# A mixture-of-experts layer: the routed experts' last projection as three F32R products

**Trace summary.** The page is one execution under the profiler, slowest core; times in us unless marked ns, Lnnn a source line. Parts: engine busy times, 40 slices in busy tenths (PEclk is TensorE's granted clock), DMA queues, the critical chain, the costliest instruction groups (busy, mean ns, idle before and its releaser), DMA issues.

```text
span 322.8 us, 5744 instructions
## 1 busy us (share of the span) xinstructions
PE 240.9 (75%) x1412; PEld 187.2 (58%) x1412; DVE 187.8 (58%) x739; ACT 153.9 (48%) x350; POOL 178.7 (55%) x208
## 2 busy tenths in 40 slices
PE   6758998888899998860499999999999999700000
PEld 5556767575676866650377777777777777500000
DVE  3696796767778677641145555555555455307980
ACT  1112684546666685520345555555555555300374
POOL 3274137577777667666025665555564655616761
PEclk9997997979999999776589999999999999955555
DMA  6970111021221212213332233222332311059524
GB/s 198 323 278 2 32 32 45 26 66 35 83 66 52 74 56 65 70 50 117 84 75 74 73 79 82 79 82 65 88 79 74 87 50 35 27 148 302 135 65 130
DMA packets 39341, 28.90 MB, mean 90 GB/s; under 512 B 4349, under 2 KB 35966, under 8 KB 39312
## 3 DMA queue, kind: packets, MB, share of 16 engines
q1 hardware_dynamic: 34992, 20.09, 22.5%
q0 software_dynamic: 4320, 8.47, 8.1%
HBM read 14.89 MB, written 12.01 MB: 83 GB/s over the span
## 4 chain that ended last, share of the span: by engine, by line
PE 37%; issue 9%; POOL 8%; ACT 2%; DVE 2%; DMA 1%; POOLq 1%; SPq 0%; ACTq 0%; DVEq 0%
PE bank L1045 12%; PE bank L1025 5%; PE bank L1027 5%; PE bank L1026 5%; PE bank L1034 4%; PE bank L1005 3%; POOL ys_dram L370 2%; POOL xs_dram L318 2%; POOL base L378 2%; POOL rstd L383 1%; ACT x_all L492 1%; DMA xs_dram<-rows,pos 1%; PE bank L921 1%; DMA xin<-xs_dram 1%; PE bank L923 1%
## 5 line engine op out<-in xcount | busy, mean ns | idle before, releaser
L370 POOL DMA_INDIRECT ys_dram<-ysb,xin x71 | 69.4, 978 | 62.1 <-DVE ysb L774 39.9
L318 POOL DMA_INDIRECT xs_dram<-rows,pos x64 | 62.0, 968 | 26.2 <-issue 17.5
L768 DVE TENSOR_TENSOR hid_r<-bank,silu_r 128x256 f32<-128x256 f32 x71 | 30.1, 424 | 52.0 <-ACT silu_r L473 52.0
L1045 PEld LDWEIGHTS bank<-w_raw,hT 128*128 128x128 f32 x284 | 37.6, 192 | 26.0 <-issue 25.8
L1045 PE MATMUL bank<-w_raw,hT 128*128 x284 | 50.5, 301 | 1.5 <-ACT hT L408 1.5
L473 ACT ACTIVATE silu_r<-bank 128x256 f32<-128x256 f32 x71 | 27.2, 384 | 21.0 <-PE bank L1027 21.0
L408 ACT ACTIVATE hT<-bank 128x256 f32<-128x256 f32 x71 | 27.2, 383 | 20.2 <-PE bank L1034 20.1
L1025 PE MATMUL bank<-w_hi,xt_hi 128*128 x71 | 35.4, 498 | 1.1 <-DVE xt_lo L761 1.1
L295 POOL TENSOR_TENSOR rstd<-vareps,neg_half 128x4 f32<-128x4 f32 x16 | 16.4, 1028 | 33.5 <-DVE vareps L515 24.4
L467 ACT ACTIVATE xt_hi<-bank 128x256 fp32r<-128x256 f32 x36 | 13.8, 385 | 33.6 <-PE bank L1005 22.8
L1027 PE MATMUL bank<-w_lo,xt_hi 128*128 x71 | 28.8, 405 | 0.0
(11 more groups left out here) (152 smaller groups left out, 509.6 us busy)
## 6 DMA issues: line engine op xcount, KB each, us to landing
xin<-xs_dram SPq DMA_DIRECT2D x71, 65.0 KB, 1.9
rows<-ys_dram SPq DMA_DIRECT2D x16, 256.0 KB, 5.2
w_raw<-experts_in SPq DMA_DIRECT2D x9, 384.0 KB, 7.0
x_all<-x_in SPq DMA_DIRECT2D x8, 256.0 KB, 6.0
rows<-rows SPq DMA_DIRECT2D x8, 256.0 KB, 2.8
out<-x_all SPq DMA_DIRECT2D x8, 256.0 KB, 2.3
ys_dram<-ysb,xin POOLq DMA_INDIRECT x71, 2.5
xs_dram<-rows,pos POOLq DMA_INDIRECT x64, 2.3
```

Source lines behind the costliest of these rows:

```text
L318: pool.indirect_dma_start(xs_dram[:, :], bass.IndirectOffsetOnAxis(pos[a % 2][:, c, k:k + 1], 0), rows[k][:, g, :], None).then_inc(rows_st ...
L370: pool.indirect_dma_start(ys_dram[:, :], bass.IndirectOffsetOnAxis(xin[j % XR][:, IDX:IDX + 1].bitcast(U32), 0), ysb[j % YR][:, :], None, ...
L768: dve.tensor_tensor(hid_r[j % 2][:, :], r_gu[j % 3][:, H:GU], silu_r[j % 2][:, :], ALU.mult).then_inc(rhid_done, 1)
L1045: last = pe.matmul(r_y[j % 2][:, 0:D], hT[j % 2][:, h * P:(h + 1) * P], wd, start=h == 0, stop=h == HH - 1)
```

**Starting point.**

| what | value |
|---|---|
| median of three runs | 324.93 us |
| the profiled execution's own time | 324.89 us |
| its span in the profile | 322.8 us |
| mean granted TensorE clock | 0.887 of full |
| TensorE (PE) busy over the span | 240.9 us, 75% |
| PE busy between 200 and 250 us, in the routed tiles | 50.00 of 50.00 us |
| VectorE, ScalarE busy in the same 50 us | 26.77, 27.16 us |
| down projection, line 1045: PE instructions | 284, four per tile |

**Computes.**

```python
logits = xf @ w_router.T                       # 8 experts
topw, topi = top_k(softmax(logits), 2)         # two experts for each token
topw = topw / sum(topw)
h1 = silu(xf @ Wg[e].T)                        # 128 -> 256
h2 = xf @ Wu[e].T                              # 128 -> 256
eo = (h1 * h2) @ Wd[e].T                       # 256 -> 128, the last projection
routed = sum over the two experts of topw * eo
x = layernorm(x + routed + shared_expert)
```

**Modification.** The down weights of the eight routed experts are split into hi and lo as well, so each split covers 768 columns of an expert instead of 512. The transposed hidden values are split too: ScalarE writes the hi part where it copied them before, VectorE the lo part. Each half of the projection is now three F32R products. The multiplication with the routing weight moves from VectorE to ScalarE, and the projection and the weighting come one tile later. The buffers xin, silu_r, hid_r and ysb lie in w_raw, over the raw weights of the routed experts, and the first load of a tile waits for the last split.

```diff
-        w_hi = sb("w_hi", [P, NX, GU], F32R)
-        w_lo = sb("w_lo", [P, NX, GU], F32R)
+        w_hi = sb("w_hi", [P, NX, 3 * H], F32R)
+        w_lo = sb("w_lo", [P, NX, 3 * H], F32R)
...
+        hT_hi = [sb(f"hT_hi{i}", [P, H], F32R) for i in range(2)]
+        hT_lo = [sb(f"hT_lo{i}", [P, H], F32R) for i in range(2)]
+        spent = w_raw[:, 0:E, :].rearrange("p e w -> p (e w)")
+        def in_spent(at, n, w):
+            assert at + n * w <= E * 3 * H
+            return [spent[:, at + i * w:at + (i + 1) * w] for i in range(n)]
+        xin = in_spent(0, XR, RW)
+        silu_r = in_spent(XR * RW, 2, H)
+        hid_r = in_spent(XR * RW + 2 * H, 2, H)
+        ysb = in_spent(XR * RW + 4 * H, YR, D)
...
+            sp.wait_ge(w_lo_done, NX)
             sp.wait_ge(table_done, 1)
...
             def split_weights(e):
+                n = 3 * H if e < SH else GU
                 act.wait_ge(w_loaded[e], 16)
-                act.activation(w_hi[:, e, :], w_raw[:, e, 0:GU], ACT.Copy).then_inc(w_hi_done, 1)
+                act.activation(w_hi[:, e, 0:n], w_raw[:, e, 0:n], ACT.Copy).then_inc(w_hi_done, 1)
...
+            def weighted(j):
+                act.wait_ge(ry_done, j + 1)
+                if j >= YR:
+                    act.wait_ge(y_stored[j % YR], 16 * (j // YR))
+                act.activation(ysb[j % YR][:, :], r_y[j % 2][:, 0:D], ACT.Copy, scale=xin[j % XR][:, WGT:WGT + 1])\
+                   .then_inc(ysb_done, 1)
...
-            for j in range(NT + 1):
+            for j in range(NT + 3):
                 if j < NT:
                     routed_silu(j)
                 if j % 2 == 0 and j // 2 + 1 < PAIRS:
                     xt_high(j // 2 + 1)
-                if j >= 1:
-                    copy_hT(j - 1)
+                if 1 <= j <= NT:
+                    hT_high(j - 1)
+                if j >= 3:
+                    weighted(j - 3)
...
+            def hT_low(j):
+                dve.wait_ge(hT_hi_done, j + 1)
+                if j >= 2:
+                    dve.wait_ge(ry_done, j - 1)
+                dve.tensor_tensor(hT_lo[j % 2][:, :], r_hT[j % 2][:, 0:H], hT_hi[j % 2][:, :].bitcast(F32), ALU.subtract)\
+                   .then_inc(hT_lo_done, 1)
...
             def routed_down(j, e):
-                pe.wait_ge(hT_copied, j + 1)
+                pe.wait_ge(hT_lo_done, j + 1)
...
                 for h in range(HH):
-                    wd = w_raw[:, bass.ds(e, 1), WD + h * P:WD + (h + 1) * P].rearrange("p e w -> p (e w)")
-                    last = pe.matmul(r_y[j % 2][:, 0:D], hT[j % 2][:, h * P:(h + 1) * P], wd, start=h == 0, stop=h == HH - 1)
+                    w = slice(h * P, (h + 1) * P)
+                    whi = w_hi[:, bass.ds(e, 1), WD + h * P:WD + (h + 1) * P].rearrange("p e w -> p (e w)")
+                    wlo = w_lo[:, bass.ds(e, 1), WD + h * P:WD + (h + 1) * P].rearrange("p e w -> p (e w)")
+                    hi, lo = hT_hi[j % 2][:, w], hT_lo[j % 2][:, w]
+                    dst = r_y[j % 2][:, 0:D]
+                    pe.matmul(dst, hi, whi, start=h == 0, stop=False)
+                    pe.matmul(dst, lo, whi, start=False, stop=False)
+                    last = pe.matmul(dst, hi, wlo, start=False, stop=h == HH - 1)
                 last.then_inc(ry_done, 1)
...
-                if j >= 2:
-                    routed_down(j - 2, experts[j - 2])
+                if j >= 3:
+                    routed_down(j - 3, experts[j - 3])
```

More of the change, by code:

```diff
@@ L132, in build @@
         pad_at = sb("pad_at", [1, E], I32)
-        xin = [sb(f"xin{i}", [P, RW]) for i in range(XR)]
         xt_hi = [sb(f"xt_hi{i}", [P, 2 * P], F32R) for i in range(2)]
         xt_lo = [sb(f"xt_lo{i}", [P, 2 * P], F32R) for i in range(2)]
[L137 to L140, removed]
+        hT_hi = [sb(f"hT_hi{i}", [P, H], F32R) for i in range(2)]
[8 more added lines that the diff above has]
+        ysb = in_spent(XR * RW + 4 * H, YR, D)
         y_in = [rows[k][:, :, 0:D].rearrange("p (b c) d -> p b c d", b=B) for k in range(K)]
@@ L203, in build @@
         up_done, rsilu_done, rhid_done = sem("up_done"), sem("rsilu_done"), sem("rhid_done")
-        hT_done, hT_copied, ry_done, ysb_done = sem("hT_done"), sem("hT_copied"), sem("ry_done"), sem("ysb_done")
+        hT_done, hT_hi_done, hT_lo_done = sem("hT_done"), sem("hT_hi_done"), sem("hT_lo_done")
+        ry_done, ysb_done = sem("ry_done"), sem("ysb_done")
         y_loaded = [sem(f"y_loaded{m}") for m in range(B // HB)]
@@ L473, in routed_silu, with hT_high @@
                 act.activation(silu_r[j % 2][:, :], r_gu[j % 3][:, 0:H], ACT.Silu).then_inc(rsilu_done, 1)
-            def copy_hT(j):
+            def hT_high(j):
                 if j >= 2:
                     act.wait_ge(ry_done, j - 1)
-                copy(hT[j % 2][:, :], r_hT[j % 2][:, 0:H], hT_done, j + 1, hT_copied)
+                copy(hT_hi[j % 2][:, :], r_hT[j % 2][:, 0:H], hT_done, j + 1, hT_hi_done)
+            def weighted(j):
[4 more added lines that the diff above has]
+                   .then_inc(ysb_done, 1)
             xt_high(0)
-            for j in range(NT + 1):
+            for j in range(NT + 3):
                 if j < NT:
@@ L638, in weights_low @@
             def weights_low(e):
+                n = 3 * H if e < SH else GU
                 dve.wait_ge(w_hi_done, e + 2 if e < SH else 1)
-                dve.tensor_tensor(w_lo[:, e, :], w_raw[:, e, 0:GU], w_hi[:, e, :].bitcast(F32), ALU.subtract).then_inc(w_lo_done, 1)
+                dve.tensor_tensor(w_lo[:, e, 0:n], w_raw[:, e, 0:n], w_hi[:, e, 0:n].bitcast(F32), ALU.subtract).then_inc(w_lo_done, 1)
             def product(a, h):
@@ L768, in routed_product @@
                 dve.tensor_tensor(hid_r[j % 2][:, :], r_gu[j % 3][:, H:GU], silu_r[j % 2][:, :], ALU.mult).then_inc(rhid_done, 1)
[L770 to L775, removed]
+            def hT_low(j):
[4 more added lines that the diff above has]
+                   .then_inc(hT_lo_done, 1)
             xt_low(0)
-            for j in range(NT + 2):
+            for j in range(NT + 1):
                 if j < NT:
                     routed_product(j)
-                if j >= 2:
-                    weighted(j - 2)
                 if j < NT and j % 2 == 0 and j // 2 + 1 < PAIRS:
                     xt_low(j // 2 + 1)
+                if j >= 1:
+                    hT_low(j - 1)
             def last_sum(b):
@@ L1021, in routed_up @@
                 hi, lo = xt_hi[j // 2 % 2][:, n], xt_lo[j // 2 % 2][:, n]
-                whi = w_hi[:, bass.ds(e, 1), :].rearrange("p e w -> p (e w)")
-                wlo = w_lo[:, bass.ds(e, 1), :].rearrange("p e w -> p (e w)")
+                whi = w_hi[:, bass.ds(e, 1), 0:GU].rearrange("p e w -> p (e w)")
+                wlo = w_lo[:, bass.ds(e, 1), 0:GU].rearrange("p e w -> p (e w)")
                 dst = r_gu[j % 3][:, :]
@@ L1031, in turn_hidden @@
                 if j >= 2:
-                    pe.wait_ge(hT_copied, j - 1)
+                    pe.wait_ge(hT_lo_done, j - 1)
                 for h in range(HH):
```

**Forecast.** The prediction took TensorE to bound the 71 routed tiles; 324.9 + 15.6 (six projection steps for four) + 1 (half-clock tiles) + 2 (splits) + 0.5 (drain) = 344 us, range 334 to 358.

**After the run.** New time over old: 1.006, so slower.

The changed kernel takes 326.39 us (median of 20 runs, 324.87 to 327.69); the kernel before takes 324.56 us in the 20 runs beside them. The ratio is 1.006, with a 95% interval of 1.0035 to 1.0085: slower by 0.6%, about 1.8 us, where 344 us was forecast.

The account below looks back on a forecast made before the run.

Parts of the forecast that it names:

- the later place of the projection: Projection and weighting one tile later: covers the extra step of hT_lo; no term in the sum.
- The price of six steps: Projection on TensorE: six F32R steps cost 0.66 us against 0.44, 0.22 us more per tile, 15.6 us over 71 tiles.
- the load sets the step: Projection's F32R products: the 0.11 us step is the loading of 128 x 128 four-byte weights, not streaming.
- an F32R step costs only the streaming of its 128 columns: Projection rival: 0.06 us a step, six cost 0.35 us, kernel near 320 us; faster by over 1% given 0.07.
- a slow stream for narrow F32R: Projection rival: narrow F32R streams at a lower rate, 0.2 us each, about 380 us; no chance of its own given.
- The wider splits: Ahead of the routed stage: splitting eight more pieces of weights on ScalarE and VectorE adds about 2 us.
- The buffers over spent weights: Buffers laid over spent weights: change no wait; no term in the sum.
- The first tiles at half clock: Start of the routed tiles: the first tiles, at half clock, add about 1 us.
- The drain: End of the kernel: the longer drain adds 0.5 us.

**Why the prediction was wrong.**

The forecast was 344 us (334 to 358); measured were 326.39 us, a ratio of 1.006 (1.0035 to 1.0085). The main cause of the outcome: two large effects cancel. Projecting one tile later takes 13.8 us away, because TensorE no longer waits for ScalarE's copy of the hidden values, and the two added instructions per tile bring about as much back.

- **The step that failed: the later place of the projection was put at nothing.** The prediction took TensorE to be the bound of the tiles and wrote that "one tile more of delay covers the extra step of hT_lo", the lo part of the hidden values; the sum has no term for a wait that goes. In fact the later place freed 0.20 us in every tile. In the kernel before, each projection started 0.15 us after ScalarE's copy of the hidden values had ended, 0.09 us after the up products before it would have let it start, and its first weight load (0.11 us) stood in the open because it waited as well. With the later place alone, and the old F32 projection, the kernel took 310.88 us against 324.65, ratio 0.958 (0.953 to 0.963), and two tiles took 2.95 us instead of 3.34. With the new products in the old place it took 372.3 us (one run), because then both splits of the hidden values stand in the open.
- **How it was missed.** The prediction held both numbers: the projection took 0.65 us of the chain, and its four instructions 4 x 0.11 = 0.44. The 0.21 us between them was not asked about. TensorE counted as 100% busy and the chain showed only TensorE, since the modelled ends of pipelined matmuls cover the gap: the up product that begins at 201.96 is drawn until 202.36, and the projection starts at 202.28. The waits of the kernel before named it "issue", 57 times from 180 to 275 us, and ScalarE's copy only once. After the move one such wait was left.
- **The price of six steps was right in mechanism and nearly in size.** Forecast were 0.22 us a tile, 15.6 us. From the kernel with the later place alone to the changed kernel two tiles go from 2.95 to 3.35 us, 0.20 us a tile, and the tiles' stage from 104.4 to 117.6 us (first up product to last), 13.2 us. In the chain the projection goes from 0.45 to 0.61 us, and the first transpose behind it from 0.22 to 0.24. The steps are 0.11 us each but the first, which is 0.06 because its load hides behind a product of 512 columns. That the load sets the step was a supposition; it is shown: with 64 instead of 128 columns in the stationary operand the kernel took 308.37 us (0.9465 of the kernel before) and a step 0.06 us; with 256 instead of 128 moving columns it took 330.2 us and a step 0.11 to 0.12 us. With one of the three products left out it took 0.955 of the kernel before, 16.3 us less than the changed kernel, where two steps of 0.11 us in 71 tiles make 15.6.
- **Both rivals that were named are out.** One was that an F32R step costs only the streaming of its 128 columns, 0.06 us (320 us); the steps take that long only with half the load. The other was a slow stream for narrow F32R, 0.2 us a step (380 us); that was the author's supposition, and no run shows it: 128 columns took 0.06 us in the half-load run, 256 took 0.12.
- **The wider splits were put at 2 us.** Alone they brought a ratio of 1.0016 (0.998 to 1.005), about 0.5 us and not apart from nothing. That the profiled execution began its tiles 2.07 us later goes with its lower granted clock between 10 and 40 us (0.65 to 0.84 against 0.83 to 1.00); four kernels with the same prologue began theirs at 158.24 to 159.79 us, the one that had the clocks of the kernel before at 158.41. The buffers over spent weights changed no wait there, as forecast: the last split begins at 146.9 us and the first load of a tile follows the last scatter of the routing's rows in both kernels, at 154.69 us before and 156.69 after. Of the 2.07 us 1.91 were there before that: in the two chains the last layer norm ahead of the routing comes at 128.53 and 130.44 us.
- **The first tiles at half clock were put at 1 us more; nothing of it shows.** The granted clock was 0.50 until 164.6 us before and 166.3 us after, and the first six tiles took 11.16 us before and 10.57 after. That is the whole 0.6 us by which the tiles' stage is shorter: in the kernel before the first projection fell into the half clock and took 0.85 us of the chain (at 163.49), and in the changed kernel it comes a tile later and at full clock (at 167.12). The price is paid at the other end, where one more projection stands behind the last up product, in the drain.
- **The drain was put at 0.5 us and is 1.3.** From the last up product to the start of the last scatter 5.87 us passed before (276.63 to 282.50) and 7.17 after (278.09 to 285.26).

The sum in its new form: 324.56 - 0.6 (the tiles' stage, 118.2 to 117.6 us) + 1.3 (drain) + 0.5 (splits) = 325.8 us, against 326.39 measured. That is 1.2 us over the kernel before, inside the interval of the ratio (1.1 to 2.8 us). What the weighting on ScalarE does was not measured by itself. ScalarE is busy for 34.66 of 50 us in the tiles, and with that weighting in place and one product fewer the kernel still came to 0.955 of the kernel before.

**What to carry to other kernels.**

Before pricing instructions in a software pipeline, add up the starts: where a line takes more of the chain than its number of steps times the step, look for the producer whose end stands a fixed distance ahead of each start (here 0.15 us), even if the engine counts as fully busy. A stage that consumes another engine's result one period later can be worth more than the arithmetic that the change is about; try it alone. Here the later place with the old F32 projection gives 310.88 us, the fastest measured kernel that leaves nothing out. At 128 moving columns this projection in F32R costs by the number of stationary loads: its three products a half need six, 0.61 us of the chain, where F32 needs four and took 0.45 us with the later place alone. What sets the step of the F32 instructions was not shown.

**What the runs showed of the hardware.**

The granted clock was 1.00 from 200 to 250 us in the profiles of the kernel after, of the later place alone, of the 256-column run and of the half-load run.

- In the chain of the kernel after, one F32R product with 128 columns to load and 128 to stream took 0.11 us after another (lines 1072 to 1074, 225.63 to 226.19). In the chain of the kernel with the later place alone, the four F32 instructions of two matmuls took 0.45 us, 0.11 each (line 1045, from 225.35). So for one half of the projection three F32R products cost 0.33 us (0.28 in the first half, whose first step took 0.06) and one F32 matmul 0.22.
- In F32R steps that followed one another without a wait, the longer of load and stream set the time in these runs, not their sum. 128 loaded and 512 streamed columns took 0.23 us (kernel after, line 1050), 128 and 256 took 0.11 to 0.12 (the 256-column run), 128 and 128 took 0.11 (kernel after, line 1073), 64 and 128 took 0.06 (the half-load run). In the kernel after, the load that began with the last up product at 211.80 let the next matmul follow at 212.03. One after the other, a load of 0.11 us and 256 columns in 0.12 us (half of 0.23) would make an estimated 0.23 us a step, where 0.12 was measured.
- GpSimd's scatters of a tile's 128 rows came as close as 1.28 us from start to start (0.98 busy, 0.30 between), in the kernel with the later place alone (268.03 and 269.31) and in the kernel before (250.38 and 251.66).
